# A graph-attention, linear-mixing and expert block on one core: more of the next head's softmax ahead of a head's sums, a rebuilt opening, and a one-pass evacuation of the mixing products

## The chip, the cores and the metric

The kernel runs on one core of one Trainium2 chip. The metric is the device time of one launch in microseconds. Three runs of the kernel before gave 1259.5, 1259.94 and 1260.87, median 1259.94. The profiled execution took 1262.26, of which the trace's span (first to last instruction) is 1260.4.

## The reference, cut to what matters

N = 625 nodes, D = 768, all in float32:

```
xn  = layernorm(x)                                   # per row
# graph part: GAT, 3 layers of 4 heads, 192 columns each
h   = relu(xn @ W_ah + b_ah)
for each layer and head:  hl = h @ W[layer]
    e[s,d] = leaky_relu(as[s] + ad[d], 0.2)          # 20625 edges
    p = exp(e - max over the edges into d);  out[d] = sum_s p*hl[s] / sum_s p
gnn = relu(concat of layers' relu(out + b)) @ W_out + b_out
# mixing part: 12 heads of 64
q, k, v = split(xn @ w_qkv);  q, k divided by their norm over the rows
y   = v * k * (q * k) / (N + sum(q) * sum(k))             # elementwise per column
mix = y @ w_proj + b_proj
x   = x + gnn + mix
# feed-forward part: attention over columns, a global layernorm, the top 2 of 8 experts, a global layernorm
return x + ffn(layernorm(x))
```

## The kernel before, in words

Edges are turned into a dense count matrix (source by target) by one-hot products, so that a head's softmax is dense: for a tile i of 125 sources and all 625 targets, prob = exp(-min(relu(row0 - as), row1 - 0.2 as)), capped at one and multiplied by count. ScalarE does the relu (L1234) and the exp (L1241), VectorE the min (L1518) and the product with the count (L1527). A head has 5 such tiles; TensorE then multiplies all of them with the head's 193 columns (the sums, "agg", L998, 50 matmuls). VectorE then makes the reciprocals of the denominators (`head_sums`, L1587 and L1589), ScalarE scales the sums into g_tm (L1350), and only then may the next head's agg overwrite the PSUM area. After each pair of heads g_tm is transposed on TensorE in three steps ("gT", L926), and ScalarE and VectorE turn each into relu's high and low part (L1261, L1263, L1561).

Every float32 product is made of three fp32r products (high by high, low by high, high by low). So each piece of weights (128 x 768 numbers) is loaded by SyncE into one of 3 raw slots, ScalarE makes the high part (L1215), VectorE the low part (L1453), in a ring of 6 slots. L903 is a product with weights stationary, L914 one with activations stationary.

The order of the work is written out in `plan()`: a list of steps that every engine goes through in the same order, each doing its own share of a step and waiting on semaphores. `pump` in a step makes the high or low parts of weights up to 6 pieces ahead. `softmax_schedule()` puts letters on steps: "a" begins a softmax tile (relu, min), "f" finishes one (exp, count), "s" begins one and finishes the one before it. They are done at the head of the step, before the step's own share. `MAX_AFTER` says after which step VectorE makes a head's maxima over the edges (`head_max`, 5 instructions, L1537). The pieces in order are:

- opening: the layernorm of the 5 row tiles of x (VectorE L1477, GpSimd L692, VectorE L1470, ScalarE L1247), their transposes "xnT" (L920) and splits (L1300, L1553); edge lists and biases turned to columns (L1007, L1019); then "ah", 6 column pieces in two halves (half 0 needs only row tiles 0 to 2), with the `bounds` of the edge lists (L1638 to L1653) and one-hot chunks (`make_chunk`, L1574 and L1581 on VectorE, L1032 on TensorE) between them;
- "h": three layers of two column groups of 5 row tiles, with the rest of the chunks between. After each tile ScalarE writes h_st, GpSimd stores it, and VectorE multiplies it with the layer's attention vectors in a_bc (L1708). a_bc has two slots; layer 2's load reuses the first;
- "mix": for each of 6 column blocks f the parts q, k and v, 36 matmuls (L903) each in two PSUM banks; between them the 12 heads' agg. For parts 0 and 1 ScalarE copies the product out (L1334) and sums its squares in place (L1335), which frees the banks; GpSimd makes factors of the sums (`mix_factors`, L751 to L757); for part 2 VectorE forms y (L1723 to L1735);
- "wo" (the product with W_out), "proj", and from about 560 us the feed-forward part, which the change leaves nearly as it is.

While the mix steps run, the wide steps (mix, gT, mzT) have only two pairs of PSUM banks, 0-1 and 2-3, which they take in turn.

## Time and profile before

| what | us |
|---|---|
| runs, median of 3 | 1259.94 (1259.5 to 1260.87) |
| profiled execution | 1262.26 |
| its span | 1260.4 |
| TensorE busy | 1192.4 (95%) |
| VectorE busy | 752.1 (60%) |
| ScalarE busy | 492.1 (39%) |
| GpSimd busy | 154.6 (12%) |
| mean granted TensorE clock | 0.978 of full |

A row of a timeline has the start, the time, the engine, the line, the operation, out<-in with shapes, the count, and in brackets the engine's idle time just before it and what ended it. PE is TensorE, DVE is VectorE, ACT is ScalarE, POOL is GpSimd, SP is SyncE. A busy TensorE is not one at its peak, so the granted clock of a stretch is read beside it: 1.00 is 2.4 GHz, 0.50 is 1.2 GHz.

### The profile page before, as it was taken

How to read it: one execution, taken by the hardware profiler on the slowest of the kernel's cores; microseconds unless marked ns; L12 is line 12 of the kernel's file. 1: busy time of each engine (PE TensorE's matmuls, PEld its weight loads, DVE VectorE, ACT ScalarE, POOL GpSimd, SP SyncE). 2: the span in 40 equal slices, each digit the busy share in tenths (PEclk: the TensorE clock that was granted, in tenths of full speed). 3: DMA queues.
4: the chain of work that ended last, by engine and by line, in shares of the span. 5: the costliest groups of instructions: out<-in, count | busy, mean ns of one | idle time of the engine just before them, and what ended most of it. 6: DMA issues, size and time to landing. Idle time of an engine off the chain costs nothing.

```text
span 1260.4 us, 20017 instructions
## 1 busy us (share of the span) xinstructions
PE 1192.4 (95%) x7793; PEld 1154.5 (92%) x7793; DVE 752.1 (60%) x1550; ACT 492.1 (39%) x761; POOL 154.6 (12%) x222
## 2 busy tenths in 40 slices
PE   5899989988999899999998979999999999999997
PEld 4788878988999899999998979999999999999996
DVE  6789875978577755467432468623662366236753
ACT  5222213257745656214113147512651265126510
POOL 2012222532221100103001110100000000000000
PEclk9899989998999899999999989999999999999998
DMA  6223344644533531822223433232222222222211
GB/s 181 74 77 110 91 95 119 178 148 115 143 76 94 134 88 45 246 67 76 87 64 125 136 98 104 65 86 77 76 75 75 78 76 71 77 80 76 63 38 61
DMA packets 142411, 121.06 MB, mean 96 GB/s; under 512 B 12208, under 2 KB 133172, under 8 KB 142322
## 3 DMA queue, kind: packets, MB, share of 16 engines
q1 hardware_dynamic: 125980, 79.60, 21.9%
q0 software_dynamic: 16016, 39.86, 11.8%
q8 instruction: 62, 1.02, 0.3%
q10 hardware_dynamic: 326, 0.37, 0.1%
q14 instruction: 27, 0.22, 0.1%
HBM read 106.74 MB, written 12.93 MB: 95 GB/s over the span
## 4 chain that ended last, share of the span: by engine, by line
PE 80%; DVE 10%; DMA 4%; ACT 2%; issue 2%; POOL 2%; DVEq 0%; SPq 0%; ACTq 0%; POOLq 0%
PE ps L903 51%; PE ps L914 18%; PE ps L998 7%; PE ps L1032 2%; DVE junk L1537 1%; DVE w_lo L1453 1%; DMA o_scr<-o_fm 1%; DVE prob L1518 1%; DVE oh_s L1581 1%; PE ps L926 1%; DMA a_bc<-in_L_gnn_a_dst_dram 1%; DMA as_row<-as_scr 1%; PE ps L1090 1%; DVE stats L1477 0%; DMA x_tm<-in_x_dram 0%
## 5 line engine op out<-in xcount | busy, mean ns | idle before, releaser
L903 PE MATMUL ps<-f_hi,w_hi 128*128 128x314 f32 x1008 | 248.7, 317 | 17.3 <-DVE w_lo L1845 5.7
L903 PE MATMUL ps<-f_lo,w_hi 128*128 128x314 f32 x1008 | 244.0, 312 | 0.0
L903 PE MATMUL ps<-f_hi,w_lo 128*128 128x314 f32 x1008 | 243.9, 312 | 0.0
L1453 DVE TENSOR_TENSOR w_lo<-w_raw,w_hi 128x768 fp32r<-128x768 f32 x185 | 177.9, 988 | 36.2 <-ACT w_hi L1215 35.8
L903 PEld LDWEIGHTS ps<-f_hi,w_hi 128*128 128x128 f32 x1008 | 176.6, 194 | 21.5 <-issue 9.1
L914 PE MATMUL ps<-w_hi,f_hi 128*125 128x384 f32 x540 | 186.8, 346 | 2.5 <-DVE f_lo L1561 1.1
L914 PE MATMUL ps<-w_lo,f_hi 128*125 128x384 f32 x540 | 183.0, 339 | 0.0
L914 PE MATMUL ps<-w_hi,f_lo 128*125 128x384 f32 x540 | 182.7, 338 | 0.0
L903 PEld LDWEIGHTS ps<-f_lo,w_hi 128*128 128x128 f32 x1008 | 176.5, 194 | 0.0
L903 PEld LDWEIGHTS ps<-f_hi,w_lo 128*128 128x128 f32 x1008 | 175.4, 193 | 0.0
L1406 ACT ACTIVATE w_hi<-w_raw 128x768 fp32r<-128x768 f32 x90 | 73.6, 840 | 167.9 <-PE ps L903 167.8
L903 PE MATMUL ps<-hid_lo,w_hi 128*128 128x314 f32 x576 | 131.2, 309 | 0.0
L903 PE MATMUL ps<-hid_hi,w_hi 128*128 128x314 f32 x576 | 130.9, 308 | 0.0
L903 PE MATMUL ps<-hid_hi,w_lo 128*128 128x314 f32 x576 | 130.6, 308 | 0.0
L1915 DVE SCALAR_TENSOR_TENSOR y_fm<-ps,gate_col,y_fm 128x626 f32<-128x626 f32 x24 | 20.9, 870 | 154.0 <-PE ps L903 154.0
L914 PEld LDWEIGHTS ps<-w_hi,f_hi 128*125 128x125 f32 x540 | 100.5, 186 | 9.5 <-issue 7.7
L998 PE MATMUL ps<-h_tm,prob 125*125 125x193 f32 x600 | 104.9, 337 | 0.0
L1215 ACT ACTIVATE w_hi<-w_raw 128x768 fp32r<-128x768 f32 x95 | 75.7, 838 | 73.4 <-PE ps L914 54.9
L998 PEld LDWEIGHTS ps<-h_tm,prob 125*125 125x125 f32 x600 | 103.1, 195 | 0.1
L914 PEld LDWEIGHTS ps<-w_lo,f_hi 128*125 128x125 f32 x540 | 100.7, 186 | 0.0
L914 PEld LDWEIGHTS ps<-w_hi,f_lo 128*125 128x125 f32 x540 | 100.6, 186 | 0.0
L903 PEld LDWEIGHTS ps<-hid_hi,w_lo 128*128 128x128 f32 x576 | 96.9, 190 | 0.0
(252 smaller groups left out, 1506.4 us busy)
## 6 DMA issues: line engine op xcount, KB each, us to landing
w_raw<-in_L_ffn_proj_w_dram SPq DMA_DIRECT2D x48, 384.0 KB, 3.4
w_raw<-in_L_ffn_fc_w_dram SPq DMA_DIRECT2D x47, 384.0 KB, 3.7
w_raw<-in_L_ffn_W_w_dram SPq DMA_DIRECT2D x24, 384.0 KB, 3.7
rows<-mz_scr POOLq DMA_DIRECT2D x24, 312.5 KB, 5.6
w_raw<-in_L_gnn_W_dram SPq DMA_DIRECT2D x18, 384.0 KB, 3.5
w_raw<-in_L_mix_w_qkv_dram SPq DMA_DIRECT2D x18, 384.0 KB, 6.4
w_raw<-in_L_gnn_W_out_dram SPq DMA_DIRECT2D x18, 384.0 KB, 4.3
h_scr<-h_st POOLq DMA_DIRECT2D x30, 188.5 KB, 5.2
```

The source lines that it names most:

```text
L903: ins = pe.matmul(ps[:, b + o:b + o + HT], w, x[:, k, c0:c0 + HT], start=(k == 0 and i == 0), stop=(k == nk - 1 and i == 2))
L914: ins = pe.matmul(ps[0:TT, b:b + 384], x, w, start=(k == 0 and i == 0), stop=(k == KC - 1 and i == 2))
L926: ins = pe.transpose(ps[0:m, b + 12 + TT * t:b + 12 + TT * t + TT], src(t), ident[0:TT, 0:TT])
L998: ins = pe.matmul(ps[0:TT, AGG + 256 * d:AGG + 256 * d + GC + 1], prob[:, i, TT * d:TT * d + TT], h_tm[:, j % 2, i, :], start=(i == 0 and ...
L1032: ins = pe.matmul(ps[64 * d:64 * d + WIN[d], b + c0:b + c0 + w], oh_d[:, od + GROUPS * d, 0:WIN[d]], oh_s[:, o + d, c0:c0 + w], start=(c = ...
L1090: ins = pe.matmul(ps[:, b + 128 * hp:b + 128 * hp + 128], q_tm[:, t, 128 * hp:128 * hp + 128], k_tm[:, t, 128 * hp:128 * hp + 128], start= ...
L1215: act.activation(w_hi[:, n % RING, :], w_raw[:, n % RAW, :], ACT.Copy).then_inc(w_hi_ready, 1)
L1406: act.activation(w_hi[:, k % RING, :], w_raw[:, k % RAW, :], ACT.Copy).then_inc(w_hi_ready, 1)
L1453: return dve.tensor_tensor(w_lo[:, n_slot, :], w_raw[:, n_raw, :], w_hi[:, n_slot, :].bitcast(F32), ALU.subtract)
L1518: dve.scalar_tensor_tensor(out=prob[:, i, :], in0=rows[0:TT, j % 2, 1, :], scalar=n_as02[:, i, j:j + 1], in1=prob[:, i, :], op0=ALU.add, o ...
L1537: dve.tensor_tensor_reduce(out=junk[:, (NT * j + d) % 2, :], in0=mask[:, d, :], in1=as_row[0:TT, j % 2, :], scale=1.0, scalar=NEG, op0=ALU ...
L1915: dve.scalar_tensor_tensor(out=v, in0=halves(1024 * p), scalar=gate_col[:, bass.ds(it, 1)], in1=v, op0=ALU.mult, op1=ALU.add).then_inc(fre ...
```

## The change

- Softmax: at a head's agg step three tiles of the next head are begun and two finished (before: one begun), ahead of that step's `head_sums` and g_tm copies; the steps up to the next agg carry two begun and three finished (before: four and five). At the first step that has softmax work, mix (2, 0), ScalarE now evacuates the product first.
- Mixing: ScalarE's copy alone frees the banks, the squares are then read from the copy in SBUF into a new tile junk_a; k's norm moves from VectorE's first operation of part 2 into GpSimd's factor (one more small instruction in `mix_factors`), and VectorE multiplies k and v without a wait for GpSimd; what follows is `mixed_rows(f)`, which for f = 3 is done at agg 2, before its `head_sums`. The maxima of head 6 move from after mix (2, 0) to after mix (2, 2).
- Opening: SyncE loads row tiles 0 to 2, weight piece 0, tiles 3 and 4, piece 1, biases, piece 2; the layernorm's third factor and the cast of the edges go from VectorE to GpSimd; tiles 3 and 4, biases and edges are handled between the first ah steps; half 0 of ah gets banks 0, 1, 4, 5; the first chunk comes one step later; 27 products of the identity with itself are issued on TensorE (11 + 6 + 2 + 8), for no output.
- a_bc of layer 2 is loaded before the second column group of layer 1 instead of after it.

The diff, cut to its changed lines ("mixed_rows" is called at the end of a part 2 step or at an agg step; new semaphores and the waits on r_loaded where r_w and r_b are first read are left out):

```diff
@@ -48 @@
-FIRST_CHUNK = 3
+WARM_AFTER = (6, 2, 8)
+WARM_AT = 2560
...
+FIRST_CHUNK = 4
@@ -113 @@
     x_step("xnT", 0)
-    x_step("edgesT", width=1, where=[4, 5])
...
     x_step("xnT", 2)
-    x_step("biasT", width=1, where=[4, 5])
@@ -141 @@
     between = {(half, fo): (lambda: some_count(1)) for half in range(2) for fo in range(KC) if half or fo >= FIRST_CHUNK}
-    between |= {(0, 0): lambda: (x_step("bounds", width=1, where=[4, 5]), x_step("xnT", 3)), (0, 1): lambda: x_step("xnT", 4)}
+    def use_banks(*which):
+        banks[:] = which
...
+    between |= {(0, 0): lambda: (x_step("biasT", width=1, where=[6, 7]), x_step("edgesT", width=1, where=[6, 7])),
+                (0, 1): lambda: (x_step("bounds", width=1, where=[6, 7]), x_step("xnT", 3, where=[2, 3])),
+                (0, 2): lambda: x_step("xnT", 4, where=[6, 7]), (0, 3): lambda: use_banks(0, 1, 2, 3, 6, 7)}
+    use_banks(0, 1, 4, 5)
@@ -247 @@
+    if (name, *args) == ("ah", 0, 0):
+        return 1 - RING
     if kind == "H" and args[1] == 0:
-        return n0 - args[0]
+        return n0 - args[0] + (RAW + 1 - RING if args[0] == 1 else 0)
@@ -263 @@
 MAX_AFTER = {("mix", 0, 0): (0,), ("mix", 0, 1): (1,), ("mix", 1, 0): (2,), ("mix", 1, 1): (3,),
-             ("mzT", 0): (4, 5), ("mix", 2, 0): (6,), ("mix", 3, 0): (7,),
+             ("mzT", 0): (4, 5), ("mix", 2, 2): (6,), ("mix", 3, 0): (7,),
...
 SUMS_FIRST = {(4, 2): 7}
+MIXED_AT = {2: 3}
@@ -278 @@
         if j:
-            ops[AGG_AT[j - 1]] += "a"
+            ops[AGG_AT[j - 1]] += "ass"
...
         between = range(lo, AGG_AT[j] + 1)[:-1] or range(AGG_AT[j], AGG_AT[j] + 1)
-        parts = ("" if j else "a") + "ssssf"
+        parts = "ssf" if j else "assssf"
@@ -620 @@
         def _(sp):
-            for t in range(NT):
-                for p0, p1 in ((0, 112), (112, 125)):
-                    sp.dma_start(x_tm[p0:p1, t, :], a["x"][TT * t + p0:TT * t + p1, :]).then_inc(x_loaded[t], 16)
+            def load_x(*tiles):
+                for t in tiles:
+                    for p0, p1 in ((0, 112), (112, 125)):
+                        sp.dma_start(x_tm[p0:p1, t, :], a["x"][TT * t + p0:TT * t + p1, :]).then_inc(x_loaded[t], 16)
...
+            load_x(0, 1, 2)
             for n, (src, c) in enumerate(pieces):
+                if n == 1:
+                    load_x(3, 4)
...
                 sp.dma_start(w_raw[:, n % RAW, :].rearrange("p (k n) -> p k n", n=c), src).then_inc(w_landed[n % RAW], 16)
-                if n == RAW - 1:
+                if n == 1:
@@ -636 @@
                         row += KC
-                    sp.dma_start(r_w[:, :, :], a["L0_ffn_r_w"].rearrange("(k p) n -> p k n", p=128)).then_inc(c_loaded, 16)
-                    sp.dma_start(r_b[:, :], a["L0_ffn_r_b"].rearrange("(a n) -> a n", a=1)).then_inc(c_loaded, 16)
+                if n == RAW - 1:
+                    sp.dma_start(r_w[:, :, :], a["L0_ffn_r_w"].rearrange("(k p) n -> p k n", p=128)).then_inc(r_loaded, 16)
+                    sp.dma_start(r_b[:, :], a["L0_ffn_r_b"].rearrange("(a n) -> a n", a=1)).then_inc(r_loaded, 16)
@@ -690 @@
                 pool.tensor_tensor(rstd[0:TT, t:t + 1], var_eps[0:TT, t:t + 1], neg_half[0:TT, 0:1], ALU.pow).then_inc(rstd_ready, 1)
+                pool.wait_ge(rstd_ready, n + 1)
+                pool.tensor_scalar(neg_mr[0:TT, t:t + 1], mv[0:TT, t, 0:1], rstd[0:TT, t:t + 1], -1.0, ALU.mult, ALU.mult
+                                   ).then_inc(nmr_ready, 1)
...
             last.then_inc(pads, 1)
-            for t in range(NT):
+            for t in range(3):
                 rstd_of(t)
+            pool.wait_ge(e_loaded, 64)
+            for w in range(2):
+                pool.tensor_copy(e_f[:, w, :], e_int[:, w, :]).then_inc(edges_f, 1)
+            rstd_of(3)
+            rstd_of(4)
@@ -718 @@
             for layer in range(L):
-                if layer == 2:
-                    load_a(2)
                 for g in range(2):
+                    if (layer, g) == (1, 1):
+                        load_a(2)
@@ -747 @@
-                wait_freed(pool, ("mix", f, 1))
+                pool.wait_ge(mix_summed, 2 * f + 2)
...
                 chain.link(pool.tensor_tensor(mix_t[:, 5:6], mix_r[:, 0:1], mix_r[:, 1:2], ALU.mult))
+                chain.link(pool.tensor_tensor(mix_t[:, 5:6], mix_t[:, 5:6], mix_r[:, 1:2], ALU.mult))
@@ -959 @@
+            def warm(n):
...
+                for _ in range(n):
+                    pe.matmul(ps[:, WARM_AT:WARM_AT + 128], ident[:, :], ident[:, :], start=True, stop=True)
...
+            pe.wait_ge(consts, 1)
+            warm(11)
@@ -1065 @@
                     chunk_transposes(b, x_tm[:, t, :]).then_inc(filled[b // 512], 1)
+                    if t < len(WARM_AFTER):
+                        warm(WARM_AFTER[t])
@@ -1264 @@
             hs = 0
-            for si, (kind, name, args, n0, job) in enumerate(STEPS):
-                for part in SOFT[si]:
+            def softmax_parts(parts):
+                for part in parts:
...
+            for si, (kind, name, args, n0, job) in enumerate(STEPS):
+                if si != FIRST_MIX + 1:
+                    softmax_parts(SOFT[si])
...
                 b = pb0(job) if job else 0
-                if name == "biasT":
-                    pump(RAW - RING)
+                if (name, *args) == ("ah", 0, 0):
+                    pump(2 - RING)
                     normalize(3, x_tm, x_tm)
+                elif (name, *args) == ("ah", 1, 0):
                     normalize(4, x_tm, x_tm)
-                elif name == "count":
+                if name == "count":
@@ -1295 @@
                             normalize(n, x_tm, x_tm)
+                        if t == 2:
+                            pump(1 - RING)
@@ -1331 @@
                         v = halves(b)
-                        chain.link(act.activation(two(dst[:, :]), v, ACT.Identity, accum_out=mix_sum[:, 2 * part:2 * part + 1]))
-                        free(act.activation(v, v, ACT.Square, accum_out=mix_sum[:, 2 * part + 1:2 * part + 2]), job)
+                        free(act.activation(two(dst[:, :]), v, ACT.Identity, accum_out=mix_sum[:, 2 * part:2 * part + 1]), job)
+                        wait_freed(act, job)
+                        act.activation(junk_a[:, :], dst[:, :], ACT.Square, accum_out=mix_sum[:, 2 * part + 1:2 * part + 2]
+                                       ).then_inc(mix_summed, 1)
+                        if si == FIRST_MIX + 1:
+                            softmax_parts(SOFT[si])
@@ -1588 @@
+            def mixed_rows(f):
+                dve.wait_ge(mix_rr, f + 1)
+                chain.link(dve.scalar_tensor_tensor(out=k_fm[:, :], in0=q_fm[:, :], scalar=mix_c[:, :], in1=k_fm[:, :],
+                                                    op0=ALU.mult, op1=ALU.mult))
+                wait_freed(dve, ("mix", f, 2))
+                chain.link(dve.tensor_tensor(t_fm[:, :], t_fm[:, :], k_fm[:, :], ALU.mult))
+                if 0 < f < KC - 1:
+                    dve.wait_ge(y_stored, 32 * f)
+                hi, lo = (y_hi[:, :], y_lo[:, :]) if f < KC - 1 else (f0_hi[:, f, :], f0_lo[:, f, :])
+                chain.link(dve.tensor_copy(hi, t_fm[:, :]))
+                dve.tensor_tensor(lo, t_fm[:, :], hi.bitcast(F32), ALU.subtract).then_inc(y_ready, 1)
@@ -1601 @@
                 ln_tile(t, x_tm)
-                if t:
-                    ln_mr(t - 1)
...
                 x_tile(t)
-            dve.wait_ge(e_loaded, 64)
-            for w in range(2):
-                dve.tensor_copy(e_f[:, w, :], e_int[:, w, :]).then_inc(edges_f, 1)
-            x_tile(3)
-            x_tile(4)
-            ln_mr(NT - 1)
@@ -1651 @@
                     dve.tensor_copy(bounds[:, :], bsm[:, 8:11]).then_inc(bounds_ready, 1)
-                    dve.wait_ge(bounds_ready, 1)
-                    dve.wait_ge(iota_set, 1)
-                    make_chunk(0)
-                elif name == "biasT":
-                    pump(RAW - RING)
-                    wait_filled(dve, job)
-                    free(dve.tensor_copy(bias_col[:, :], ps[:, b:b + 60]), job)
-                    dve.wait_ge(edges_f, 2)
-                    for i, op in enumerate((ALU.min, ALU.max)):
-                        dve.tensor_reduce(e_ends[0:EP, i:i + 1], e_f[:, 1, :], AX_X, op).then_inc(edges_f, 1)
@@ -1684 @@
                     c = slice(TT * t, TT * t + TT)
+                    if name == "xnT" and t == 2:
+                        pump(1 - RING)
                     lo_part(lo[:, :, c], hi[:, :, c], chunks_of(b), job)
+                    if name == "xnT" and t == NT - 1:
+                        dve.wait_ge(bounds_ready, 1)
+                        dve.wait_ge(iota_set, 1)
+                        make_chunk(0)
...
                     c = slice(313 * half, 313 * half + 313)
+                    if (fo, half) == (0, 0):
+                        pump(2 - RING)
+                        x_tile(3)
+                        key = ("biasT",)
+                        wait_filled(dve, key)
+                        free(dve.tensor_copy(bias_col[:, :], ps[:, pb0(key):pb0(key) + 60]), key)
+                        dve.wait_ge(edges_f, 2)
+                        for i, op in enumerate((ALU.min, ALU.max)):
+                            dve.tensor_reduce(e_ends[0:EP, i:i + 1], e_f[:, 1, :], AX_X, op).then_inc(edges_f, 1)
+                        pump(RAW - RING)
+                    elif (fo, half) == (1, 0):
+                        x_tile(4)
@@ -1718 @@
-                        dve.wait_ge(mix_rr, f + 1)
+                        wait_freed(dve, ("mix", f, 1))
                         wait_filled(dve, job)
-                        free(dve.scalar_tensor_tensor(out=two(t_fm[:, :]), in0=two(k_fm[:, :]), scalar=mix_r[:, 1:2],
-                                                      in1=halves(b), op0=ALU.mult, op1=ALU.mult), job)
+                        free(dve.tensor_tensor(two(t_fm[:, :]), two(k_fm[:, :]), halves(b), ALU.mult), job)
...
                             head_sums(SUMS_FIRST[f, part])
-                        chain.link(dve.scalar_tensor_tensor(out=k_fm[:, :], in0=q_fm[:, :], scalar=mix_c[:, :], in1=k_fm[:, :],
-                                                            op0=ALU.mult, op1=ALU.mult))
-                        wait_freed(dve, job)
-                        chain.link(dve.tensor_tensor(t_fm[:, :], t_fm[:, :], k_fm[:, :], ALU.mult))
-                        if 0 < f < KC - 1:
-                            dve.wait_ge(y_stored, 32 * f)
-                        hi, lo = (y_hi[:, :], y_lo[:, :]) if f < KC - 1 else (f0_hi[:, f, :], f0_lo[:, f, :])
-                        chain.link(dve.tensor_copy(hi, t_fm[:, :]))
-                        dve.tensor_tensor(lo, t_fm[:, :], hi.bitcast(F32), ALU.subtract).then_inc(y_ready, 1)
+                        if f not in MIXED_AT.values():
+                            mixed_rows(f)
                 elif name == "agg":
+                    if args[0] in MIXED_AT:
+                        mixed_rows(MIXED_AT[args[0]])
```

## Rows read from the trace of the kernel before

**Rows 1.** The page's part 1: busy time of the engines, share of the span.
```profile
PE 1192.4 (95%) x7793; PEld 1154.5 (92%) x7793; DVE 752.1 (60%) x1550; ACT 492.1 (39%) x761; POOL 154.6 (12%) x222
```
**Rows 2.** TensorE's waits: line, releaser, us in total, times, longest.
```profile
PE ps L926 <- ACT relu_t L1261: 6.7, 4, 3.9
...
PE ps L1032 <- DVE oh_s L1581: 5.5, 2, 5.0
PE ps L903 <- DVE f_lo L1553: 4.9, 1, 4.9
PE ps L903 <- ACT ps L1335: 4.8, 1, 4.8
```
**Rows 3.** Stretches: length, then busy (count) of PE, PEld, DVE, ACT, POOL, clock, DMA.
```profile
18.20:22.90 4.70, 4.70 (x18) 4.66 (x18) 2.84 (x6) 2.26 (x3) 0.00 (x0) 1.00 0.77 219
...
35.30:40.40 5.10, 5.04 (x20) 4.72 (x22) 1.64 (x4) 0.00 (x0) 0.00 (x0) 0.50 0.00 0
...
166.90:175.30 8.40, 3.45 (x22) 3.08 (x18) 3.84 (x16) 0.49 (x1) 1.90 (x2) 0.92 1.03 229
175.30:182.10 6.80, 6.77 (x30) 5.25 (x30) 4.55 (x20) 0.00 (x0) 0.00 (x0) 0.60 0.08 22
...
262.40:269.30 6.90, 6.84 (x36) 6.84 (x37) 6.75 (x15) 4.20 (x9) 0.00 (x0) 0.75 0.18 62
...
301.40:308.80 7.40, 2.99 (x23) 2.21 (x21) 7.29 (x11) 5.08 (x8) 0.00 (x0) 0.88 0.34 93
308.80:319.30 10.50, 10.50 (x51) 10.50 (x51) 4.97 (x7) 4.30 (x7) 3.83 (x7) 0.76 0.32 83
...
342.60:350.70 8.10, 8.10 (x53) 8.10 (x51) 5.46 (x7) 5.59 (x9) 4.30 (x9) 1.00 0.34 83
...
421.90:428.40 6.50, 2.51 (x17) 2.04 (x16) 4.99 (x7) 6.44 (x12) 2.49 (x3) 0.85 0.94 201
```
**Rows 4.** Timeline of ScalarE and VectorE in the opening.
```profile
12.10 1.03 ACT L1247 ACTIVATE x_tm<-x_tm,neg_mr,rstd 125x768 f32<-125x768 f32 x1
...
17.11 2.69 DVE L1453 TENSOR_TENSOR w_lo<-w_raw,w_hi 128x768 fp32r<-128x768 f32 x3
...
32.62 1.84 DVE L1581 TENSOR_SCALAR oh_s<-iota,e_col 128x625 f16<-128x625 f16 x6
```
**Rows 5.** Timeline of GpSimd and VectorE around layer 2's a_bc.
```profile
164.07 0.56 POOL L711 DMA_DIRECT2D a_bc<-in_L_gnn_a_dst_dram  x1
...
172.55 0.36 DVE L1708 CUSTOM_DVE_ANT_0 junk<-h_st,a_bc 125x192 bf16<-125x192 f32 x1 [4.56 <-DMA a_bc<-in_L_gnn_a_dst_dram]
```
**Rows 6.** VectorE and ScalarE by line, 225 to 480 us: busy, mean ns, idle before.
```profile
L1518 DVE SCALAR_TENSOR_TENSOR prob<-rows,n_as,prob 125x625 f32<-125x625 f32 x55 | 47.5, 867 | 27.5 <-ACT prob L1234 27.5
L1527 DVE SCALAR_TENSOR_TENSOR prob<-prob,count 125x625 f32<-125x625 f32 x54 | 43.5, 805 | 0.3
L1537 DVE CUSTOM_DVE_ANT_0 junk<-mask,as_row 125x625 bf16<-125x625 bf16 x55 | 40.9, 807 | 0.6 <-DMA as_row<-as_scr 0.6
...
L1335 ACT ACTIVATE ps<-ps 128x626 f32<-128x626 f32 x10 | 6.8, 677 | 0.3
...
L1334 ACT ACTIVATE k_fm<-ps 128x626 f32<-128x626 f32 x4 | 2.8, 690 | 2.6 <-PE ps L903 2.6
```
**Rows 7.** Timeline around the first heads (ScalarE, GpSimd, VectorE).
```profile
257.71 1.52 ACT L1234 ACTIVATE prob<-rows,n_as 125x625 f32<-125x625 f32 x2 [11.26 <-DMA rows<-mz_scr]
...
270.13 0.72 POOL L751 TENSOR_TENSOR mix_r<-mix_sum,neg_half 128x2 f32<-128x2 f32 x1 [11.95 <-ACT ps L1335]
...
274.93 0.20 POOL L757 TENSOR_TENSOR mix_c<-mix_t 128x1 f32<-128x1 f32 x1
...
296.36 0.16 DVE L1587 TENSOR_SCALAR den<-ps 125x5 f32<-125x5 f32 x1
```
**Rows 8.** Timeline of VectorE after the agg of head 7.
```profile
417.18 0.83 DVE L1727 SCALAR_TENSOR_TENSOR k_fm<-q_fm,mix_c,k_fm 128x626 f32<-128x626 f32 x1
...
419.42 0.81 DVE L1735 TENSOR_TENSOR y_lo<-t_fm,y_hi 128x626 fp32r<-128x626 f32 x1
```

More of the change, by code:

```diff
@@ L376, in gnn_block @@
     ln_bias = small("ln_bias", [128, KC])
+    FCB = o[0]
     fcb_all = small("fcb_all", [128, 2 * QC * NE])
@@ L418, in gnn_block @@
     junk = take("junk", [125, 2, N], BF16)
+    junk_a = at("junk_a", [128, TP], BF16, FCB)
     o[0] = B
@@ L488, in gnn_block @@
         x_loaded = [sem(f"x_loaded{t}") for t in range(NT)]
-        e_loaded, c_loaded = sem("e_loaded"), sem("c_loaded")
+        e_loaded, c_loaded, r_loaded = sem("e_loaded"), sem("c_loaded"), sem("r_loaded")
         e_pad = sem("e_pad")
@@ L1017, in _ @@
                 elif name == "biasT":
-                    pe.wait_ge(c_loaded, 16 * 12)
+                    pe.wait_ge(c_loaded, 16 * 10)
                     pe.transpose(ps[:, b:b + 60], bias_row[:, :], ident[0:60, 0:60]).then_inc(filled[b // 512], 1)
@@ L1120, in _ @@
                     wait_freed(pe, PSUM.last[6])
+                    pe.wait_ge(r_loaded, 32)
                     for i, col in enumerate((36, 42)):
@@ L1464, in free @@
                 ins.then_inc(freed[PSUM.at[key][0]], 1)
-            def ln_mr(n):
-                t = n % NT
-                dve.wait_ge(rstd_ready, n + 1)
-                dve.scalar_tensor_tensor(out=neg_mr[0:TT, t:t + 1], in0=mv[0:TT, t, 0:1], scalar=-1.0, in1=rstd[0:TT, t:t + 1],
-                                         op0=ALU.mult, op1=ALU.mult).then_inc(nmr_ready, 1)
             def ln_tile(n, src):
@@ L1760, in _ @@
                         ln_tile(NT + t, x2)
-                        ln_mr(NT + t)
                 elif name == "qk":
@@ L1825, in _ @@
                     dve.wait_ge(gate_rows, 1)
+                    dve.wait_ge(r_loaded, 32)
                     chain.link(dve.tensor_tensor(gr(0), ps[0:1, ROWS + 24:ROWS + 32], r_b[:, :], ALU.add))
```

2 lines of the change are left out of this document (1 added, 1 removed).

## The prediction

> **What bounds the kernel now.** I read the page's busy times first: TensorE is busy for 95% of the span [rows 1], so only its idle time and the stretches in which its clock is halved can be won; work saved on another engine counts only where TensorE waits for it. Its waits, longest first, then give four places that the change touches [rows 2]: 5.0 us before a one-hot chunk, 4.9 us before an ah product, 4.8 us for ScalarE's evacuation of a mix product, and 6.7 us in the gT and mzT transposes for relu. Last, the stretches show what each wait costs beyond itself [rows 3]: after the 4.9 us pause in the opening the clock is 0.50 for the next 5.1 us, after the 5.0 us pause at 170 us it is 0.60 for 6.8 us, after 262.4 it is 0.75, and the agg at 308.8 takes 10.5 us, where one at full clock (342.6) takes 8.1. "Slow" below is busy time times (1 - clock).
>
> **a_bc of layer 2.** VectorE waits 4.56 us for it and TensorE behind VectorE [rows 5]: TensorE works 3.45 of 8.40 us, so 4.95 is idle, and then 6.77 x 0.40 = 2.7 us go to the slow clock [rows 3]: 7.65 together. The load took 172.5 - 164.1 = 8.4 us from issue [rows 5]. It is now issued five h tiles earlier; the stretch from 182 on has a tile with its chunk in some 4.3 us, so 21 us, more than twice what it needs. Its two issues (0.56 each) stand ahead of a store of h_st, which has three buffers: hidden; without that cover 1.1 us. The slot is free, as layer 0 is over. I take 7.5; bounds 5.0 (if the clock falls anyway) and 7.7.
>
> **Mixing evacuation.** ScalarE's queue holds head 0's first softmax ahead of the evacuation of mix (2, 0) and waits 11.26 us for rows that land at 257.7 [rows 7]. With the evacuation first, and freed by the copy alone, the 4.8 us wait and 6.84 x 0.25 = 1.7 us of slow clock go: 6.5 for TensorE at this point [rows 2, 3]. But the rows still land when they did, 0.4 us later by the added instruction of `mix_factors` (its seven take 270.13 to 275.13, 0.7 each [rows 7]), and what is late next is VectorE. The square should cost what it did: 677 ns in place, and the copy that writes SBUF takes 690 [rows 6]. GpSimd's instruction I take at 0.4, between the 0.20 and 0.72 that its small ones show [rows 7].
> The Trainium skill, SBUF — State Buffer, section "Who interferes with whom", says that a VectorE instruction with two SBUF inputs and a GpSimd one that reads SBUF block each other for their whole length, which speaks against moving factors to GpSimd: 0.72 beside VectorE's min and product and 0.20 beside a wait agree. By the rule the added one can cost a whole min, 0.87 instead of 0.4, and agg 1 would come 0.5 later than said below.
>
> **Softmax, head by head.** A tile costs VectorE a min and a product, 867 and 805 ns [rows 6]; neighbours overlap by 0.08, so 1.5 us; ScalarE needs 1.35. A head's maxima take 3.65 (5 at 0.73 apart, [rows 6]), `mixed_rows` 3.05 (417.18 to 420.23 [rows 8]), low parts 0.9 each. I walk the queues from the landing of the rows, taken as 258.1, on the time base of the trace before.
> - Head 0: tiles ready from 261 to 269.1; agg 0 runs 262.5 to 271 (before 269.3 to 277.4).
> - VectorE then has one low part and v's product (270.8), waits for GpSimd until 271.5, `mixed_rows(2)` 274.5, maxima of head 6 278.1, and only now head 1's three mins and two products (3.8 us, 281.9) and the sums of head 0, which TensorE finished at 271. g_tm is copied at 283.9, so agg 1 begins there, against 287.98: 4.1 won instead of 6.5.
> - Head 1's rest, maxima of head 7 with their end (4.2), two low parts, three mins and two products of head 2: the sums of head 1 at 298.2. Before they began at 296.36 [rows 7]. Agg 1 ended at 292 and mix (3, 2) at 297.1; gT starts at 300.2 against 301.4. Three tiles ahead of the sums help a VectorE that is idle then and hinder one that is late; here it is late.
> - The three gT and the mzT then take 6.5 instead of the 7.4 of the stretch at 301.4 [rows 3], as fewer exps and no `mixed_rows(3)` stand between the relus. Agg 2 starts at 306.7 against 308.8: 2.1 won. It stays slow (2.5), since TensorE pauses three times just before.
> - `mixed_rows(3)` ahead of the sums of head 2 puts these 2.9 us later, of the 5.4 that mix (4, 0) takes. Hidden; without that cover 2.9 less. At 338 gT is bound by the copy, square, start and relu on ScalarE, in the same order as before: 0. At 390 two softmax parts fewer stand among the gacc additions: 0.5 won. At 479 another 0.6.
> - After agg 7 (it ends at 416.5) the sums stand in the step before, so VectorE does `mixed_rows(4)` first and begins head 8's tiles at 420.1, and ScalarE, which now has two exps ahead of the g_tm copies, is done with these at 424.6 instead of 419.0. mix (5, 0) ends at 421.9, so gT waits 2.7, and the last gT ends at 431.4 instead of 428.45 [rows 3 and 8]: 3.0 lost.
> Sum of mixing and softmax: 2.1 + 0.5 + 0.6 - 3.0 = 0.2; I take 0.5. Bounds: -6 (each of four late sums 1.5 worse) and +12 (the 6.5 kept whole, and 2.5 + 3 of the two slow gT and agg stretches).
>
> **Opening.** Before, the first ah product starts at 18.20. ScalarE's normalization of tile 2 (12.10 [rows 4]) waited behind VectorE's tiles; with the factor on GpSimd (a small instruction 0.2 to 0.7, as in `mix_factors`) I get 11.3, xnT 2 done on TensorE at 14.0, its low part at 15.7, and w_lo 0 before that: ah (0, 0) at 15.9, 2.3 earlier. The products with the identity cost nothing (TensorE is waiting), except 0.5 at xnT 1. The first ah took 4.70 for 18 matmuls [rows 3], 2.0 over its full-clock time of 2.7: the clock's record says 1.00 there, but the time per matmul is that of the 0.50 stretch at 35.3 (5.04 for 20). With TensorE kept at work from 8 to 16 I count half of that. Then VectorE bounds. It has from 15.7: six low parts (0.9 each by row w_lo, 2.69 for three), tiles 3 and 4 (2.8), biases and ends of the edges (1.4), bounds (3.35), splits (3.0), addresses (2.1), the first chunk (2.4 with its 1.84 [rows 4]): some 20, and two idle times, 2.2 for w_hi 2 (ScalarE makes it after the first relu) and 3.1 for tile 4 (GpSimd, normalization, relu in a row). So chunk 0 is ready at 41.4, ah (5, 0) ends at 44.7, chunk 1 at 45.7, against 48.0: 2.3 won. The pauses of 2.5 and 3.3 us that this leaves in TensorE may slow its clock as the one at 35.3 did (2.5 [rows 3]), and piece 1 now comes behind tiles 3 and 4. I take 1.5; bounds -2 (both happen) and +7 (VectorE without idle).
>
> The added work on GpSimd in the second layernorm, and waits for r_w there, lie under proj and the gate: 0. Without that cover 0.5 for each of five tiles.
>
> **Sum.** 7.5 + 0.5 + 1.5 = 9.5 off the profiled 1262.26: 1252.8; that lies 2.3 over the median of the runs, so 1259.94 - 9.5 = 1250.4.
>
> **Rivals.**
> - VectorE catches up (20%). If it is idle more than I count, agg 1 and gT start as TensorE allows: mixing and softmax give +8 to 12, the opening 3 to 5: 1240. For: its share is 60% [rows 1]. Against: between 262.4 and 269.3 it is busy for 6.75 of 6.90 [rows 3].
> - The late sums cost more (15%). Every agg step now has 3.0 us more of VectorE ahead of its sums; if at four heads, not two, the last tile's product ends after agg plus the next product, 4 x 1.5 = 6 go, and the opening gives nothing: 1258.
> - Slower than before (4%): the same mechanism at each of the heads 0 to 4, 6, 7 and 10 that have a single or double mix step or gT behind them. 3 us of extra queue at 8 places is 24, of which 5.4 or more of product hide what fits; the place is the row L1587 after an agg, and it decides from 2.3 us late on average: 8 x 2.3 = 18 lost against 17 won elsewhere: 1261 or more.
> - The change does not do what it says for a_bc (3%): the earlier load is held by the queue on GpSimd or shares DMA with the weights, which are 8.46 us late once more: 1258.
> - The opening gives nothing (18%): ah (0, 0) runs at half clock in spite of the products with the identity (27 small ones with waits between them) and so does TensorE after its two pauses. The row at 18.20 was slow right behind transposes [rows 3]. 0 instead of 1.5: 1251.9. Against: TensorE has almost no pause from 8 to 16.
>
> **How the numbers follow.** The forecast, 1250.4, has 40%. 1250.4 +- 4 is its own range. Both ends are moved until 2 in 10 are left out: 1240.5 to 1257.5. Runs of this kernel spread by 0.1%, so 0.2%, 2.5 us, is what can be told from no change: faster 91%, same 5%, slower 4%.
>
> **What would show it.** a_bc: no wait for it, clock 1.00 from 160 to 200. Evacuation: no wait on L1335 in a mix product. Late sums: the den row of head 1 some 6 us after its agg's end, and TensorE waiting for g_tm before agg 1, before the first gT, and for 2.7 us after mix (5, 0). Opening: first ah before 16.5, chunk 0 at 40 to 42, VectorE idle for w_hi 2. The prediction is wrong if den follows each agg within 1 us (too slow a forecast), or if TensorE's wait before gT exceeds 4 us at more than three places (too fast).

## The result, and the profile after

The changed kernel takes 1255.63 us (median of 7 runs, 1254.54 to 1257.57), the kernel before 1260.32 beside it (7 runs): ratio 0.9962, 95% interval 0.9953 to 0.9971. That is 4.7 us faster, where 9.5 off the median were forecast. The profiled execution took 1255.32 us. Faster was right; the time lies inside the range, but half of the gain is missing. One of the ten runs of z2 below took 1573.54 us at a mean clock of 0.69 and is left out of its median.

The page's part 1 (busy us, share, instructions; [rows 1]) has VectorE as busy as before and TensorE at the same 95%:

```profile
PE 1193.5 (95%) x7847; PEld 1154.7 (92%) x7847; DVE 753.5 (60%) x1538; ACT 493.0 (39%) x761; POOL 166.5 (13%) x240
```

TensorE's waits after the change (line, releaser, us in total, times, longest), against [rows 2]:

```profile
PE ps L952 <- ACT g_tm L1398: 5.9, 2, 3.1
...
PE ps L952 <- ACT relu_t L1298: 4.6, 3, 2.1
PE ps L946 <- DVE e_lo L1686: 4.4, 1, 4.4
PE ps L1066 <- DVE oh_s L1622: 3.8, 7, 0.7
PE ps L952 <- DVE t_fm L1776: 2.5, 1, 2.5
...
PE ps L952 <- ACT q_fm L1378: 1.9, 1, 1.9
...
PE ps L952 <- ACT k_fm L1378: 1.9, 1, 1.9
...
PE ps L1032 <- ACT g_tm L1398: 1.6, 1, 1.6
```

The three single waits of about 5 us are gone. In their place stand 5.9 + 1.6 us for g_tm, the copies behind the head sums, which TensorE did not wait for before, seven short waits for one-hot columns, and the new 4.4 for `bounds` (the row with e_lo) in the opening. The stretches (columns as in [rows 3]):

```profile
15.24:18.02 2.78, 2.78 (x19) 2.60 (x19) 1.90 (x5) 0.00 (x0) 0.63 (x2) 1.00 0.81 208
25.10:29.50 4.40, 0.00 (x0) 0.00 (x1) 1.51 (x6) 3.52 (x6) 3.01 (x6) 0.95 0.25 81
29.50:32.50 3.00, 3.00 (x13) 3.00 (x14) 2.73 (x10) 2.21 (x4) 0.00 (x0) 0.51 0.00 0
160.00:200.00 40.00, 38.30 (x255) 32.72 (x254) 31.51 (x138) 9.18 (x16) 10.28 (x9) 1.00 0.39 104
247.00:253.90 6.90, 6.90 (x49) 6.90 (x48) 5.20 (x11) 3.96 (x6) 0.54 (x1) 1.00 0.86 295
289.40:299.60 10.20, 4.51 (x22) 3.61 (x22) 6.99 (x12) 8.28 (x15) 2.91 (x4) 0.62 0.31 85
299.60:308.90 9.30, 9.30 (x52) 9.30 (x51) 6.62 (x9) 5.92 (x9) 0.55 (x1) 0.87 0.02 3
327.60:334.10 6.50, 2.55 (x17) 2.08 (x16) 4.35 (x6) 6.44 (x12) 1.14 (x3) 0.90 0.75 170
334.10:343.20 9.10, 9.10 (x52) 9.10 (x51) 6.82 (x9) 6.64 (x10) 4.23 (x8) 0.88 0.34 80
414.20:423.50 9.30, 3.15 (x17) 2.54 (x16) 6.48 (x9) 9.24 (x19) 3.43 (x5) 0.71 0.86 188
423.50:434.00 10.50, 10.50 (x52) 10.50 (x51) 6.84 (x9) 6.69 (x10) 0.00 (x0) 0.77 0.34 88
```

The first ah product takes 2.78 us. Before it took 4.98, from 18.20 to 23.18: the window of 4.70 in [rows 3] ends inside it. Behind the new pause of 4.4 us the clock is 0.51 for 3.0 us. The stretch of a_bc's old stall has TensorE at work for 38.3 of 40 at clock 1.00, and the one ahead of agg 0 is at 1.00 where it was 0.75. The losses are in the transposes: 10.2 us from the end of mix (3, 2) to agg 2, 6.5 at the gT ahead of agg 4, 9.3 at the one ahead of agg 8 (7.4, 4.55 and 6.5 in the trace before), and agg 4 at a clock of 0.88.

To see where the time came and went I put the same step of TensorE side by side in two traces and took the difference of its start, "the lead" over the trace before. At the first h tiles the changed kernel's order is one chunk behind, so 0.93 us (one chunk in either trace) are taken off there. asT is the first transpose behind the h phase, mzT 0 stands behind the first six mix products. In us:

| step (start before) | after | x3 | z1 | z2 | y3 | y1 | y4 |
|---|---|---|---|---|---|---|---|
| second h tile (77.1) | 5.3 | 4.7 | 3.5 | 3.6 | 4.0 | 0.7 | 4.7 |
| asT (210.8) | 8.1 | 8.0 | 6.9 | 6.9 | 6.8 | 1.2 | 7.6 |
| mzT 0 (245.0) | 8.1 | 7.4 | 7.0 | 6.2 | 6.4 | 1.2 | 7.2 |
| agg 0 (269.3) | 15.4 | 14.3 | 14.0 | 11.7 | 8.3 | 1.1 | 14.2 |
| agg 1 (288.0) | 12.2 | 11.2 | 10.5 | 11.3 | 8.3 | 1.1 | 11.6 |
| agg 2 (308.8) | 9.2 | 10.1 | 9.9 | 7.7 | 8.0 | 1.5 | 8.2 |
| agg 4 (342.6) | 8.5 | 11.8 | 10.3 | 8.1 | 8.2 | 3.2 | 8.9 |
| agg 5 (366.6) | 7.5 | 10.1 | 10.3 | 5.7 | 8.2 | 1.5 | 6.9 |
| agg 8 (428.5) | 5.0 | 10.1 | 10.7 | 2.7 | 8.2 | -1.0 | 2.4 |
| end (1260.4) | 6.9 | 12.0 | 12.9 | 5.8 | 7.7 | -0.9 | 3.6 |

x3, z1, z2, y3, y1 and y4 are experiments below. The end of the trace shows 6.9 and the medians 4.7: the profiled execution of before was 2.3 us over its median. Three places of it look slow by chance. Agg 2 took 10.53 us there and 9.18 in x2, whose code is the same at that point; the wait for m_tm near 680 us was 2.9 and is 1.5 after; and y1 and x2, which have its opening unchanged, lead it by 0.7 and 0.8 us at the second h tile. None of these belongs to the change. The trace after is in turn the fastest of its kind there: over the eight traces with the changed opening and `FIRST_CHUNK = 4` the lead at the second h tile is 3.5 to 5.3.

The head sums by themselves: from the end of an agg on TensorE to the start of its den on VectorE, the kernel before has 2.06 us at head 0 and 0.04 at every other head. The changed one has 9.99, 6.15, 2.12 and 2.78 at heads 0 to 3, and 0.04 from head 4 on. VectorE ahead of the den of head 1:

```profile
285.58 0.95 DVE L1501 TENSOR_TENSOR w_lo<-w_raw,w_hi 128x768 fp32r<-128x768 f32 x1
286.45 1.64 DVE L1559 SCALAR_TENSOR_TENSOR prob<-rows,n_as,prob 125x625 f32<-125x625 f32 x2
288.11 0.81 DVE L1568 SCALAR_TENSOR_TENSOR prob<-prob,count 125x625 f32<-125x625 f32 x1
288.83 0.86 DVE L1559 SCALAR_TENSOR_TENSOR prob<-rows,n_as,prob 125x625 f32<-125x625 f32 x1
289.62 0.80 DVE L1568 SCALAR_TENSOR_TENSOR prob<-prob,count 125x625 f32<-125x625 f32 x1
290.34 0.15 DVE L1628 TENSOR_SCALAR den<-ps 125x5 f32<-125x5 f32 x1
```

Three mins (L1559) and two products (L1568) stand between the split and the sums (L1628), though TensorE had finished at 284.2. Behind agg 7 den is on time, and ScalarE's queue does the same to the copies:

```profile
413.19 0.73 ACT L1278 ACTIVATE prob<-prob 125x625 f32<-125x625 f32 x1 [7.99 <-DVE prob L1559]
413.83 0.80 ACT L1271 ACTIVATE prob<-rows,n_as 125x625 f32<-125x625 f32 x1
414.53 0.71 ACT L1278 ACTIVATE prob<-prob 125x625 f32<-125x625 f32 x1
415.15 1.64 ACT L1398 ACTIVATE g_tm<-ps,rden 125x192 f32<-125x192 f32 x5
...
418.72 0.70 ACT L1378 ACTIVATE q_fm<-ps 128x626 f32<-128x626 f32 x1
```

TensorE ended mix (5, 0) at 414.22; g_tm (L1398) is copied from 415.15 to 416.8 behind two exps, and q_fm, which frees the bank of the next transposes, from 418.7 to 419.4.

### The profile page after: what moved, and what is told of

Same layout as the page of the kernel before. It is cut to its first block, busy times and chain, and to the rows that moved or that the text cites. A ratio compares the mean times of both kernels' runs of the same rounds, so it can differ in the third digit from the quotient of the medians.

```text
span 1253.5 us, 20133 instructions
## 1 busy us (share of the span) xinstructions
PE 1193.5 (95%) x7847; PEld 1154.7 (92%) x7847; DVE 753.5 (60%) x1538; ACT 493.0 (39%) x761; POOL 166.5 (13%) x240
## 3 DMA queue, kind: packets, MB, share of 16 engines
q0 software_dynamic: 16016, 39.86, 11.8%
## 4 chain that ended last, share of the span: by engine, by line
PE 77%; DVE 10%; ACT 4%; issue 3%; DMA 3%; POOL 2%; DVEq 1%; SPq 0%; ACTq 0%; POOLq 0%
PE ps L929 49%; PE ps L940 18%; PE ps L1032 6%; PE ps L1066 1%; DVE oh_s L1622 1%; DVE w_lo L1501 1%; DVE prob L1559 1%; DMA rows<-mz_scr 1%; PE ps L952 1%; DMA o_scr<-o_fm 1%; DVE prob L1568 1%; DVE junk L1761 1%; ACT prob L1271 1%; DVE junk L1578 1%; PE ps L1126 1%
## 5 line engine op out<-in xcount | busy, mean ns | idle before, releaser
L929 PE MATMUL ps<-f_hi,w_hi 128*128 128x314 f32 x1008 | 246.0, 314 | 8.0 <-DVE w_lo L1892 5.7
L929 PE MATMUL ps<-f_lo,w_hi 128*128 128x314 f32 x1008 | 241.4, 309 | 0.0
L929 PEld LDWEIGHTS ps<-f_hi,w_hi 128*128 128x128 f32 x1008 | 174.4, 192 | 11.3 <-issue 9.5
```

Source lines behind the costliest of these rows:

```text
L929: ins = pe.matmul(ps[:, b + o:b + o + HT], w, x[:, k, c0:c0 + HT], start=(k == 0 and i == 0), stop=(k == nk - 1 and i == 2))
```

## The experiments

Each was timed against the kernel before on the same chip; gains are differences of medians. The x runs were timed together, so were the y runs and the z runs, each group on another chip, and the changed kernel apart from all three. The four medians of before are 1260.32 to 1260.99, so a difference between two of these groups is uncertain by some 0.7 us more than their intervals say. x2, z1 and z4 have five runs, x3, y2, y3 and z3 four. The parts of the opening other than the products with the identity and the first chunk's place, and of the mixing edit other than ScalarE's order, were not tried one by one.

**x1 and x2: what the load of a_bc is worth.** x1 is the changed kernel with

```
-                for g in range(2):
-                    if (layer, g) == (1, 1):
-                        load_a(2)
+                if layer == 2:
+                    load_a(2)
+                for g in range(2):
```

> The changed kernel with the two loads of a_bc of layer 2 issued where they were before, behind the stores of layer 1; nothing else differs. In the comparison of the two profiles TensorE's gain over the kernel before stood at 3.9 to 4.6 us from the h tile at 119 us to the one before a_bc's wait, and at 8.1 to 10.1 behind it, so three readings are open. Theory A (the term was sized right, and what is missing was lost elsewhere): this kernel is 5.5 to 7.5 us slower than the changed one, some 1262, with a wait of 4 to 5 us for VectorE in the first h tile of layer 2 and a clock near 0.6 behind it. Rival B (VectorE, late with its chunks, had become the bound and took the gain back): 2.5 to 4 us slower, some 1259, since the chunks catch up while TensorE stands. Rival C (the load was hidden anyway once the opening was earlier): under 1 us slower.

x2 is the kernel before with the opposite edit.

> The kernel before with only the loads of a_bc of layer 2 moved ahead, to the second half of layer 1. The forecast took 7.5 us for this edit (bounds 5.0 and 7.7). Theory A: 5.5 to 7.5 us faster than before, 1253 to 1255, with no stall in the first h tile of layer 2. Rival B: 2.5 to 4 us faster, some 1257, as waits for one-hot chunks come in its place. If this kernel gains more than the late load costs in the changed kernel, the rest is lost to the later chunks of the changed kernel.

x1: 1263.57 us, 7.9 slower than the changed kernel (ratio to before 1.0024, 1.0015 to 1.0034). Its trace is 5.7 later at asT; where the rest of the 7.9 comes from is open. x2: 1254.99, 5.4 faster than before (0.9959, 0.9945 to 0.9974); its trace takes 6.4 us at this place. In x1 the stall is back:

```profile
PE ps L1066 <- DVE oh_s L1622: 7.3, 6, 4.4
```

Theory A holds (its 5.5 to 7.5 missed by 0.1 and 0.4 us), B and C fall: the load is worth 5.4 to 7.9 by the runs and 6.4 by the trace. It alone brings as much as the whole change (5.4 and 4.7 are not told apart), and without it the rest of the change is 3.2 us slower than before, so something else in the change loses time.

**x3: the old softmax order in the changed kernel.**

```
-            ops[AGG_AT[j - 1]] += "ass"
+            ops[AGG_AT[j - 1]] += "a"
-        parts = "ssf" if j else "assssf"
+        parts = ("" if j else "a") + "ssssf"
```

> The changed kernel with the softmax order of before (one tile of the next head begun ahead of a head's sums, four finished behind them, one start and finish per step), with the new evacuation, opening and a_bc as they are. In the profile after, TensorE's gain over before falls from 15.4 us at agg 0 to 4.9 at agg 9, with waits for g_tm of 1.6, 3.1 and 2.7 us and for the copies and relus ahead of gT. Theory L (late head sums: the three mins and two products ahead of the sums make these late): 4 to 8 us faster than the changed kernel, 1248 to 1252, and the sums of heads 0, 1, 3 and 7 come within some 2 us of their agg's end. Rival M (the rows of head 1 and the amount of VectorE work set the pace whatever the order, so that the evacuation's gain is lost again in either): within 1.5 us of the changed kernel. Rival N (the order is worth what it was made for): 2 us or more slower, with waits for prob inside the aggs.

1250.84 us (0.993, 0.9914 to 0.9947): 4.8 faster than the changed kernel. The delays of den (from the end of a head's agg) are 6.88, 3.65, and 0.04 from head 2 on. M and N fall. Theory L has the time right, but not its second half: the sums of heads 0 and 1 are still late by more than 2 us. The table says where: the lead is lost in the changed kernel at the first gT (agg 1 to 2: 3.0 against 1.2), at the second (agg 2 to 4: -0.7 against +1.8) and behind agg 7 (agg 5 to 8: 2.5 against 0).

**x4: no products with the identity.** The calls of `warm` are left out.

> The changed kernel without the 27 products with the identity in the opening; nothing else differs. In the profile after, the first ah product took 2.78 us for its 18 matmuls, and before 4.98; the transposes of xnT took 0.67 each after and 1.48 before. Theory W (these products keep the clock at its upper level, and that is part of why the opening gave 5 to 6 us and not 1.5): the first ah product takes 4.5 to 5 us again, and TensorE's first h tile starts 2 to 3 us later; the time is 1.5 to 3 us longer. Rival V (VectorE bounds the opening, so the slow product hides beside it): the first h tile within 0.7 us of the changed kernel's, and the time the same.

1259.53 us (0.9993, 0.9984 to 1.0003), 3.9 slower than the changed kernel. The first ah product is slow again; it takes 4.98 us, from 15.50 to 20.48, of which this window has the most:

```profile
15.50:20.10 4.60, 4.59 (x18) 4.60 (x18) 2.25 (x5) 1.22 (x2) 0.81 (x2) 1.00 0.71 179
```

The second h tile comes 2.1 us later and asT 2.0 later (a lead of 6.0 against 8.1). The other traces with the products have leads of 3.5 to 5.3 at that tile, and this one has 3.2, so the 2.1 are the most that it can be. V falls, and W holds, by more than its range. The rest of the 3.9 is open: in the traces 1.4 of it are at the agg behind the second gT, which took 10.51 us here and 9.07 in the changed kernel, but 10.39 in x1 and 10.04 in z3, which have the products too. x3 is 4.2 faster than x2, and that is all that opening and evacuation bring together beside a_bc. By the medians the products with the identity are nearly the whole of it, if they are worth the same with the old softmax order.

**y1: the new order alone, in the kernel before.**

> The kernel before with only the new softmax order: three tiles begun and two finished ahead of a head's sums. The old order in the changed kernel (run x3) took 4.8 us off. Theory L (late sums): 3 to 6 us slower than before, 1263 to 1266, with waits for g_tm before agg 1, before the first gT and after mix (5, 0). It may cost less here than there, since at agg 1 the late rows hold VectorE anyway. Rival P (the loss comes only together with the new order of ScalarE's evacuation, which puts head 1's work behind head 0's late softmax): within 1.5 us of before.

1260.82 against 1260.71 (1.000, 0.999 to 1.0011): rival P's time. In its trace den is late by 5.25, 3.32 and 0.19 us at heads 0 to 2, less than in the changed kernel: agg 0 comes 24 us after mzT 0 there and 17 in the changed kernel, behind rows that land at the same distance. Behind agg 7 the copies end 7.8 us after the agg, as in the changed kernel, and the same 2.9 us are lost, but 1.2 come back at the agg of head 8 (9.26 us against 10.43 before), and 1.7 at agg 2 by the slow place of the trace before. So in this trace the order costs nothing at heads 0 to 3; I take it that it is dear there only where TensorE runs early, which one trace does not show.

**y2 and z4: the first chunk one step earlier.** `FIRST_CHUNK = 3` and a `some_count(1)` behind the fourth ah product, with the old softmax order (y2) or z1's (z4).

> The changed kernel with the old softmax order (as x3) and the first one-hot chunk one step earlier, behind the fourth ah product instead of the fifth, as it was before. In the profile after, 2.3 us of the opening's gain go in the h phase at 94 to 130 us, in waits for one-hot columns, and TensorE is one chunk (0.93 us) behind the order of before throughout. Theory C (chunks one step later make VectorE the bound there): the 2.3 us stay won, and this kernel is 1 to 2.5 us faster than x3. Rival D (the chunk is not ready at that step, so TensorE waits for it in the opening): 0 to 1.5 us slower than x3, with the same gain at 130 us.

> z1 with the first one-hot chunk one step earlier, as in y2 (1249.6, against 1250.8 for x3 in another call). In y2 TensorE waited 1.6 us for chunk 0, worked at a clock of 0.5 to 0.8 behind it, and was 3.8 us later at the first h tile; by asT both were equal, with 1.6 instead of 4.4 us of waits for one-hot columns. Theory V2 (either way asT is set by VectorE, so where TensorE waits is indifferent): within 1 us of z1. Rival: 1 to 1.5 us faster than z1, as the medians of y2 and x3 stand.

y2: 1249.60 us (0.9909, 0.9889 to 0.993), x3 1250.84 (0.993): not told apart. z4: 1249.03 (0.9905, 0.9891 to 0.9918), z1 1249.42. y2 pays in the opening:

```profile
35.40:42.80 7.40, 5.68 (x32) 4.35 (x32) 5.33 (x18) 0.99 (x2) 5.05 (x4) 0.77 0.77 230
```

1.57 us of wait for chunk 0 and a clock of 0.77; its lead at the second h tile is 1.5, and 7.9 at asT, where x3 has 4.7 and 8.0. Rival D is right in the place, V2 in the sum: asT comes within 0.5 us of the same time wherever TensorE waited.

**z3: less work for VectorE in the h phase.** In layers 0 and 1 the attention products go over 48 of 192 channels; the kernel leaves out the rest of these sums, so it is a probe and no replacement.

```
+                            gc = GC // 4 if layer < 2 else GC
```

> The changed kernel with the attention products of layers 0 and 1 (a_src and a_dst against h) taken over a quarter of each head's channels; the rest of these sums is left out. It takes some 10 us of work from VectorE in the first 27 h tiles (80 products of 0.35 us) and nothing from TensorE. In the changed kernel TensorE's gain from the opening is 5.3 us at the first h tile and at asT 3.8 of it is gone, in waits for one-hot columns. Theory V (VectorE's pace in the h phase takes the gain back): TensorE's waits for oh_s before 165 us go, and asT comes 1.5 to 3.5 us earlier, at 199 to 201 instead of 202.7. Rival G (the waits come from where the splits of the weights and the loops for a new row block stand in the queue, not from VectorE's amount of work): the waits stay within 1 us, and asT comes under 1 us earlier.

1251.44 us (0.9928, 0.9913 to 0.9943), 4.2 faster than the changed kernel. Of the waits for one-hot columns, seven for oh_s and two for oh_d in the changed kernel, these are left:

```profile
PE ps L1083 <- DVE oh_d L1710: 0.6, 2, 0.4
```

The lead at asT is 13.0 instead of 8.1: theory V holds, and by more (5.0 us) than its own range.

**y3: ScalarE's order at the mix product.** x3 with head 0's softmax ahead of the evacuation of mix (2, 0) again.

> The changed kernel with the old softmax order (as x3), and on ScalarE head 0's first softmax parts ahead of the evacuation of mix (2, 0) again, as before; the evacuation still frees its banks with the copy. The forecast took 6.5 us for TensorE at this point. Theory E (the order on ScalarE is what removes the wait of 4.8 us and its slow clock): agg 0 starts 5 to 7 us later than in x3, and of this 4 to 6 us are left at the end: 1255 to 1257. Rival F (VectorE, which waits for the same rows, makes it up by agg 1): 1 to 2 us slower than x3, 1252 to 1253. If the copy's earlier release had been what counts, nothing changes.

1252.47 us (0.9927, 0.9908 to 0.9945), 1.6 more than x3's median, but with four runs each the two are not told apart. The traces show it: the new order gives 5.0 us at agg 0 (from mzT 0: 6.9 against 1.9), and of these 1.9 are left at agg 1 and 0.8 at agg 8. E falls and rival F holds.

**y4: the two further tiles just behind the sums.**

```
-            ops[AGG_AT[j - 1]] += "ass"
+            ops[AGG_AT[j - 1]] += "a"
+            ops[AGG_AT[j - 1] + 1] += "ss"
```

> The changed kernel with one tile begun ahead of a head's sums, as before, and the other two starts and finishes of the new order in the step right behind them; the rest as in the changed kernel. It has the same work as early as it can be had without a place ahead of the sums. Theory L (what costs is the place ahead of the sums): as fast as x3 or up to 1.5 us faster, 1249.5 to 1251. Rival Q (what costs is the bunching of mins, products and exps in one step, wherever it stands): near the changed kernel, 1254 to 1256, with the waits moved to the evacuation of the mix products and the relus of gT.

1258.85 us (0.9988, 0.9978 to 0.9997): 8 slower than x3 and 3.2 slower than the changed kernel, more than rival Q had. The delays of den are those of x3 to 0.01 us, so the sums are not late at all. What is late is the next thing in the queue:

```profile
PE ps L953 <- DVE t_fm L1777: 6.1, 1, 6.1
...
PE ps L953 <- ACT q_fm L1379: 3.3, 1, 3.3
PE ps L953 <- DVE gacc L1793: 3.2, 1, 3.2
```

In x3 these are 3.1, 1.9 and 1.7. Theory L as I had put it (the place ahead of the sums is what costs) falls. What costs is the bunch ahead of anything that TensorE needs soon: the sums in one order, a product's evacuation in the other.

**z1 and z2: by place.** z1 has the new order at all heads but those behind agg 1, 3 and 7, z2 at these three alone.

```
+        early = j - 1 in (0, 2, 4, 5, 6, 8, 9, 10)
-            ops[AGG_AT[j - 1]] += "ass"
+            ops[AGG_AT[j - 1]] += "ass" if early else "a"
-        parts = "ssf" if j else "assssf"
+        parts = ("ssf" if early else "ssssf") if j else "assssf"
```

> The changed kernel with the new softmax order at every head but three: behind heads 1, 3 and 7, whose sums have one or two mix products and then the transposes of g_tm behind them, the order of before (one tile begun ahead of the sums, four finished later). From the landmarks of after and x3 the new order cost 1.8 us at the first gT, 1.9 at the second, 2.5 behind agg 7, and near nothing elsewhere. Theory R (only where gT stands behind a single or double mix step does the order cost): this kernel takes back 4 to 5.5 us, 1250 to 1251.5, as fast as x3. Rival S (the cost is spread over all heads, and the three places are where it shows): it takes back 1 to 2.5 us, 1253 to 1254.5, with new waits at other aggs.

> The complement: the new softmax order behind heads 1, 3 and 7 alone, the order of before at the others. Theory R: it keeps nearly the whole cost, 1254 to 1256, with waits for g_tm ahead of the first gT and behind mix (5, 0), and of 3.5 to 4 us in the gT at 328. Rival S: 2 to 3.5 us faster than the changed kernel, 1252 to 1253.5.

z1: 1249.42 us (0.9917, 0.9903 to 0.993), 6.2 faster than the changed kernel. z2: 1256.80 (0.9973, 0.9964 to 0.9983), not told apart from the changed kernel. Theory R holds, with 0.6 and 0.8 us outside its ranges, and S falls: the whole loss sits at three places. In z1 TensorE waits for no g_tm ahead of a gT, and the second gT with its agg is as it was before:

```profile
327.60:332.40 4.80, 2.09 (x17) 1.63 (x16) 3.49 (x5) 4.74 (x10) 0.00 (x0) 1.00 0.77 185
332.30:340.40 8.10, 8.10 (x53) 8.10 (x51) 6.97 (x10) 7.78 (x13) 5.43 (x10) 1.00 0.59 125
```

The changed kernel's 9.07 us for that agg is a lucky one: in the five other traces whose gT takes 6.2 to 6.6 us at this place it is 10.04 to 10.51. z1 and z4 are faster than both kernels: 11.6 and 12.0 us under before. x3 is 1.4 us behind z1 and not told apart from it, so the new order brings nothing clear at the other heads either.

## Why the prediction was half right

**a_bc: right in the mechanism and near in size.** 7.5 forecast inside 5.0 to 7.7; 5.4 and 7.9 by medians, 6.4 in x2's trace. No wait is left and the clock is 1.00.

**Evacuation: right at the spot, and nearly nothing of it lasts.** Agg 0 and 1 gained 7.3 and 4.1 from mzT 0; 6.8 and 4.1 were forecast. The square takes 0.73 us (0.68 forecast), and the rows land 12.8 us after mzT 0 (12.7 before). y3 against x3 shows that with the old softmax order 0.8 us of the 5.0 that ScalarE's order brings is left at agg 8. That den and gT come late for head 1 was computed to half a microsecond (290.1 and 292.1 on this time base; 290.34 and 292.56 measured), and so was the price behind agg 7 (3.0; measured 2.9, with the wait of 2.7 as 2.71).

**Softmax, head by head: the step that failed.** I summed 0.2 and took 0.5; -0.4 of the sum belongs between mzT 0 and agg 8. Measured there is -3.1, and -4.4 without the 1.2 to 1.35 that agg 2 gives by the slow profile of before. Two terms there are wrong. "At 338 gT is bound by the copy, square, start and relu on ScalarE, in the same order as before: 0": den of head 3 is 2.78 us late, so ScalarE copies g_tm and then k_fm late; gT takes 6.50 instead of 4.55, and the agg behind it 9.07 instead of 8.04. Together 3.0 (z1, without the new order there: 4.75 and 8.04). I had walked VectorE's queue past heads 0, 1 and 7 and carried heads 2 and 3 over from the trace before. And 7.0 instead of 6.5 for gT and mzT at 292 with its later start cost 1.0. The 0.6 at 479 did not come. The rival "late sums cost more" named the mechanism (1258, four heads late by about 1.5 each on TensorE): there are three, at 1.8, 3.0 and 2.9 us, and the opening did not give nothing. This is the missing half of the gain: the old order everywhere takes 4.8 us off the changed kernel (x3), the old order behind heads 1, 3 and 7 alone 6.2 (z1), where 4.8 of the forecast 9.5 are missing.

**Opening: the number near by luck, the working wrong.** The walk gave 2.3 at chunk 1, of which I took 1.5, and 5.3 arrived at the h phase in this trace. The first ah product got the full 2.2 of its slow clock, not half (x4); I had read its time as 4.70, from a window that ends inside it. Chunk 0's columns were ready at 37.8 instead of 41.4:

```profile
20.94 0.96 DVE L1501 TENSOR_TENSOR w_lo<-w_raw,w_hi 128x768 fp32r<-128x768 f32 x1 [1.75 <-ACT w_hi L1252]
27.91 0.58 DVE L1602 TENSOR_TENSOR f_lo<-relu_t,f_hi 128x313 fp32r<-128x313 f32 x1 [2.99 <-ACT f_hi L1300]
...
32.52 1.80 DVE L1501 TENSOR_TENSOR w_lo<-w_raw,w_hi 128x768 fp32r<-128x768 f32 x2
...
36.04 1.83 DVE L1622 TENSOR_SCALAR oh_s<-iota,e_col 128x625 f16<-128x625 f16 x6
```

The two idle times of VectorE are there, 1.75 and 2.99 (2.2 and 3.1 forecast), with a third of 1.11 for the biases. But the 2.1 us for addresses were not needed, and only four low parts of weights stood behind 15.7, not six: two were made before it. The splits took the 3.0 forecast. TensorE had one pause of 4.4 us where I had two of 2.5 and 3.3. Then 3.6 of the 5.3 went in the h phase: at asT the changed kernel leads by 8.1, of which 6.4 are a_bc's and 1.7 left for the opening. VectorE sets the pace there (z3, and y2 with x3), so a TensorE that is early only waits. I had stopped the walk at chunk 1, so that 1.7 is near 1.5 is luck; and it is the upper end, as x3, y3, y4, z1 and z2 lead by 6.8 to 8.0 at asT.

**The added GpSimd instruction: cheap or dear by its neighbour.** `mix_factors` at mix (2, *) and (3, *):

```profile
262.58 0.19 POOL L782 TENSOR_TENSOR mix_t<-mix_t,mix_r 128x1 f32<-128x1 f32 x1
...
289.83 0.64 POOL L782 TENSOR_TENSOR mix_t<-mix_t,mix_r 128x1 f32<-128x1 f32 x1
```

It takes 0.19 us at four of the six column blocks, 0.64 at mix (3, *) beside VectorE's product of prob and count, and 0.68 at mix (4, *) beside a split of relu_t, both with two inputs in SBUF; 0.4 was taken. In x3 it takes 0.19 beside VectorE's product of k_fm with PSUM. The trace agrees with the Trainium skill, SBUF — State Buffer, section "Who interferes with whom", that a VectorE instruction with two SBUF inputs and a GpSimd instruction that reads SBUF contend. The 0.72 that I had read as such a case is none: it is the power instruction (L751), which takes 0.72 at 502.04 in the trace before too, with VectorE idle. TensorE has no wait for these factors.

**The chances.** The step on mixing and softmax had bounds of -6 and +12; it came out at -3 to -4.5, inside them. The likeliest case should have had the late heads counted one by one.

## What to carry to other kernels

When work is moved ahead in an in-order queue, write down for every place the first thing behind it that the bounding engine needs, and when: five wo steps behind an agg hid the moved tiles, one mix product ahead of transposes did not, and moving them from before the sums to behind them only changed what was late (y4). A gain on the bounding engine must be followed to the next point where another engine sets the pace; the opening's 5.3 us became at most 1.7 there. A schedule of this kind is better given per head (z1) than by one new rule for all, though here z1 is not told apart from the old rule at every head (x3).
